# The gate product of a mixture of experts with its weights stationary and the tokens moving

## The diff under test

The gate's weights (8 columns) become the stationary operand and the tokens the moving one, in two parts: columns 0 to 373 of `at` into bank 6, ahead of the transposes of tiles 3 and 4, and columns 374 to 625 into bank 7 behind them. The result has 8 rows. ScalarE copies each part to `gate_rows` in SBUF: the first ahead of its casts of weight pieces 0 and 1, the second ahead of those of pieces 2 and 3. TensorE turns the rows back by five transposes into columns 384 to 423 of bank 7, after the first half of the shared expert's first step, and the exponential reads them there.

```diff
--- before.py
+++ after.py
@@ -40,6 +40,7 @@
 CELLS = 128 * 3072
 NEG_W = 1024
 PARTS = ((0, 112), (112, 125))
+GATE_COLS = ((0, 3 * P - 1), (3 * P - 1, N + 1))
 ROW_PARTS = (((0, 128),),) * 4 + (PARTS,)
 HEADS1 = 8
 DH1 = D // HEADS1
@@ -168,6 +169,7 @@
         hid_t, hid_rows, raw4, raw5, y_sb = zone([("hid_t", [128, 2, IC, CAP], F32R), ("hid_rows", [128, INTER], F32),
                                                    ("raw4", [128, PIECE], F32), ("raw5", [128, PIECE], F32), ("y_sb", [128, D], F32)])
         sb("zone_d", [128, T * N + 4 * D], F32)
+        _, gate_rows = zone([("under_gate", [128, PIECE], F32), ("gate_rows", [8, TP], F32)])
         raw3, xg = zone([("raw3", [128, PIECE], F32), ("xg", [128, D], F32)])
 
         _, slot_hot, entries = zone([("under_hot", [128, PIECE], F32), ("slot_hot", [P, 2 * T, 128], F32), ("entries", [P, 2 * T, NB, 3], F32)])
@@ -276,6 +278,7 @@
         mixr_done = sem("mixr_done")
         mixo_done = sem("mixo_done")
         xagain_loaded = sem("xagain_loaded")
+        gate_part, gate_moved = sem("gate_part"), sem("gate_moved")
         gate_full, gate_exp, gate_done = sem("gate_full"), sem("gate_exp"), sem("gate_done")
         gw_hi, gw_lo = sem("gw_hi"), sem("gw_lo")
         eraw_loaded = [sem(f"eraw_loaded{i}") for i in range(6)]
@@ -863,12 +866,16 @@
             dense(1)
 
 
+            act.wait_ge(gate_part, 1)
+            act.copy(gate_rows[:, 0:3 * P - 1], ps[0:8, 6, 0:3 * P - 1]).then_inc(gate_moved, 1)
             split_hi(None, (0, 1))
             transposed_hi(3, 3)
             transposed_hi(3, 4)
+            act.wait_ge(gate_part, 2)
+            act.copy(gate_rows[:, 3 * P - 1:TP], ps[0:8, 7, 0:2 * P + 2]).then_inc(gate_moved, 1)
             split_hi(None, (2, 3))
             act.wait_ge(gate_full, 1)
-            act.activation(gate_s[:, :, :], ps[0:P, 7, 0:T * 8].rearrange("p (t e) -> p t e", t=T), ACT.Exp,
+            act.activation(gate_s[:, :, :], ps[0:P, 7, 384:384 + T * 8].rearrange("p (t e) -> p t e", t=T), ACT.Exp,
                            scale=-1.0).then_inc(gate_exp, 1)
 
 
@@ -1687,21 +1694,26 @@
             pe.wait_ge(mm_used, 50)
             dense(1)
 
-            def gate_product(t):
-                pe.wait_ge(tr_lo, 3 * T + t + 1)
+            def gate_product(n):
+                a, b_ = GATE_COLS[n]
+                pe.wait_ge(tr_lo, 3 * T + (3, T)[n])
                 for k in range(KC):
-                    last = mm3(ps[0:P, 7, t * 8:(t + 1) * 8], lambda s: at[:, s, k, t * P:(t + 1) * P],
-                               lambda s: (gate_w_hi, gate_w_lo)[s][:, k, :], k == 0, k == KC - 1)
-                return last
-
-            transposes(3, 3, xf)
+                    last = mm3(ps[0:8, 6 + n, 0:b_ - a], lambda s: (gate_w_hi, gate_w_lo)[s][:, k, :],
+                               lambda s: at[:, s, k, a:b_], k == 0, k == KC - 1)
+                last.then_inc(gate_part, 1)
+
+            def gate_columns():
+                for t in range(T):
+                    pe.wait_ge(gate_moved, 1 if t < 2 else 2)
+                    last = pe.transpose(ps[0:P, 7, 384 + t * 8:392 + t * 8], gate_rows[:, t * P:(t + 1) * P], ident[0:8, 0:8])
+                last.then_inc(gate_full, 1)
+
             pe.wait_ge(gw_lo, 1)
             pe.wait_ge(elu_max[1], 4)
-            for t in range(3):
-                gate_product(t)
+            gate_product(0)
+            transposes(3, 3, xf)
             transposes(3, 4, xf)
-            gate_product(3)
-            gate_product(4).then_inc(gate_full, 1)
+            gate_product(1)
 
 
             w13 = [[we[:, 2 * m + s, :].rearrange("p (k i) -> p k i", i=INTER) for s in range(2)] for m in range(2)]
@@ -1715,6 +1727,8 @@
                 if j >= 2:
                     pe.wait_ge(hid_f, j - 1)
                 for m in range(2):
+                    if (j, m) == (0, 1):
+                        gate_columns()
                     for n, (a, b_) in enumerate(((0, 314), (314, TP))):
                         bank = 4 * (j % 2) + 2 * m + n
                         if j == 2 and bank == 3:
```

## The program it belongs to

```python
def _gate(x2, gate_weight, gate_bias):           # x2: (625, 768), gate_weight: (8, 768)
    scores = jax.nn.sigmoid(x2 @ gate_weight.T)
    s = scores + gate_bias
    ...                                          # best two of four groups, best two experts in them
    _, idx = lax.top_k(masked, TOPK)
    w = jnp.take_along_axis(scores, idx, axis=1)
    w = w / (w.sum(-1, keepdims=True) + 1e-06) * ROUTE_SCALE
    return (w, idx)

x = x + gnn(xn, src, dst) + mix(xn)
xf = _layernorm(x)
weights, indices = _gate(xf, gate_weight, gate_bias)
h = silu(xf @ w1[e].T) * (xf @ w3[e].T)           # 8 routed experts, inner width 512
y = sum over the two experts of a token of cw * (h @ w2[e].T)
z = (silu(xf @ sw1.T) * (xf @ sw3.T)) @ sw2.T     # the shared expert, all tokens
return x + y + z
```

## The kernel as it stood

| | |
|---|---|
| median of 3 runs | 1355.69 us (1349.91 to 1360.41) |
| profiled execution | 1358.63 us, span 1356.6 us |
| PE / PEld busy | 1052.7 us (78%) / 871.2 us (64%) |
| DVE busy | 938.6 us (69%) |
| ACT busy | 605.8 us (45%) |
| POOL busy | 582.1 us (43%) |
| granted TensorE clock, mean | 0.862 |
| gate product | 1034.8 to 1054.9 us of the span |

### Profiler output for the unedited kernel

How to read it: one execution, slowest core, us unless ns; L and a number is a source line. 1 busy time by engine, 2 the same in 40 slices (tenths; PEclk the granted TensorE clock), 3 DMA queues, 4 the chain that set the end, 5 groups by cost and what they waited for, 6 DMA issues and landing times.

```text
span 1356.6 us, 16309 instructions
## 1 busy us (share of the span) xinstructions
PE 1052.7 (78%) x5539; PEld 871.2 (64%) x5539; DVE 938.6 (69%) x1818; ACT 605.8 (45%) x820; POOL 582.1 (43%) x581
## 2 busy tenths in 40 slices
PE   5966755555551978998999999818897998999992
PEld 5964433333331977997778787706656997888882
DVE  6549888888885997444444445474557656999994
ACT  4106555555554987100443434411145224777770
POOL 1026777777771000015777777776200000333330
PEclk9998577877776888897899999957996899999995
DMA  9956777777765420357777767758403027999995
GB/s 339 372 187 185 208 209 212 211 208 211 209 204 228 175 71 13 107 163 232 225 231 235 228 203 209 256 166 230 131 1 127 1 105 306 398 402 399 402 357 195
DMA packets 84664, 289.93 MB, mean 214 GB/s; under 512 B 15737, under 2 KB 37535, under 8 KB 83955
## 3 DMA queue, kind: packets, MB, share of 16 engines
q0 software_dynamic: 34464, 143.72, 35.1%
q1 hardware_dynamic: 46642, 131.15, 26.5%
q10 hardware_dynamic: 3488, 14.16, 2.6%
HBM read 257.37 MB, written 31.62 MB: 213 GB/s over the span
## 4 chain that ended last, share of the span: by engine, by line
PE 38%; POOL 31%; issue 12%; DVE 10%; DMA 6%; ACT 3%; SPq 0%; DVEq 0%; POOLq 0%; ACTq 0%
POOL dense_logits L598 10%; PE ps L1509 10%; POOL ring_s L586 10%; PE ps L1510 10%; PE ps L1511 10%; POOL ring_d L592 10%; DMA ring_d<-table_dst,dst_i 3%; PE ps L1606 3%; PE ps L1590 1%; PE ps L1540 1%; ACT de L755 1%; DMA y_in<-y_rows 1%; DVE tree L1169 1%; DVE tree L1171 1%; PE ps L1763 1%
## 5 line engine op out<-in xcount | busy, mean ns | idle before, releaser
L586 POOL DMA_INDIRECT ring_s<-table_src,src_i x168 | 171.6, 1022 | 317.3 <-DVE fd_stage L974 249.6
L1569 PE MATMUL ps<-hot_s,hot_d 128*125 128x512 f16 (+1 forms) x840 | 181.0, 381 | 139.8 <-ACT hot_d L717 133.0
L1569 PEld LDWEIGHTS ps<-hot_s,hot_d 128*125 128x125 f16 x840 | 115.3, 178 | 205.7 <-DVE hot_s L1055 147.0
L598 POOL DMA_INDIRECT dense_logits<-logits,cell_i x168 | 174.6, 1039 | 54.4 <-issue 50.6
L592 POOL DMA_INDIRECT ring_d<-table_dst,dst_i x168 | 164.5, 979 | 76.4 <-issue 50.6
L1102 DVE SCALAR_TENSOR_TENSOR ring_d<-ring_s,ps 128x768 f32<-128x768 f32 x84 | 80.1, 953 | 148.4 <-DMA ring_d<-table_dst,dst_i 148.3
L726 ACT COPY ps<-ring_d 128x480 f32<-128x480 f32 x84 | 47.3, 563 | 175.1 <-DMA ring_d<-table_dst,dst_i 167.7
L1509 PE MATMUL ps<-wp,at 128*125 128x384 f32 x300 | 107.1, 357 | 11.5 <-issue 4.4
L626 POOL COPY gather_i<-lst 128x1 int32 (+1 forms) x16 | 7.4, 465 | 233.6 <-DVE lst L1429 141.9
L1511 PE MATMUL ps<-wp,at 128*125 128x384 f32 x300 | 104.6, 349 | 0.0
L1510 PE MATMUL ps<-wp,at 128*125 128x384 f32 x300 | 104.6, 349 | 0.0
(11 more groups left out here) (257 smaller groups left out, 2546.6 us busy)
## 6 DMA issues: line engine op xcount, KB each, us to landing
eraw<-in_moe_w_dram SPq DMA_DIRECT2D x50, 768.0 KB, 6.8
raw<-in_moe_w_dram SPq DMA_DIRECT2D x44, 768.0 KB, 7.2
dense_logits<-neg ACTq DMA_DIRECT2D x1, 12288.0 KB, 40.8
mix_w<-in_qkv_wT_dram SPq DMA_DIRECT2D x18, 384.0 KB, 5.6
dl_a<-dense_logits SPq DMA_DIRECT2D x2, 2500.0 KB, 9.4
dl_b<-dense_logits SPq DMA_DIRECT2D x2, 2500.0 KB, 10.0
y_in<-y_rows SPq DMA_DIRECT2D x4, 768.0 KB, 6.5
ring_s<-table_src,src_i POOLq DMA_INDIRECT x168, 4.3
```

The lines of the kernel that those rows point to most:

```text
L586: pool.indirect_dma_start(out=ring_s[p, j, 0:WL[l]], out_offset=None, in_=table_src[l], in_offset=bass.IndirectOffsetOnAxis(ap=src_i[p, t: ...
L598: pool.indirect_dma_start(out=dense_logits[l], out_offset=bass.IndirectOffsetOnAxis(ap=cell_i[p, t:t + 1], axis=0), in_=logits[p, t, 0:HL[ ...
L1569: last = pe.matmul(ps[0:P, b, o:o + s1 - s0], hot_d[:, j, c * P:(c + 1) * P], hot_s[:, j, s0:s1], start=start and (n <= 5 or n == 9), stop ...
```

## On the chip

The edit cost 0.71% of the run time.

The kernel became slower: a median of 1364.93 us (1357.68 to 1377.42, 15 runs) against 1355.77 us (1349.87 to 1361.67, 15 runs). The ratio is 1.0071, with a 95% interval of 1.0051 to 1.0091, that is +9.6 us (+6.9 to +12.3). The profiled execution has a span of 1365.5 us, 1356.6 before.

What follows compares the result with a forecast made beforehand. The shared expert's start was taken to be bound by its weight pieces, which the change delays. Later expert start (5 us, or about 3) and gate result (1.5) gave +3 to +7, likeliest +5.5: 1361 us, 8 in 10 between 1354 and 1367.

Steps and rivals of the forecast that it cites:

- the expert's later start: At the shared expert's start: weight casts and subtractions wait behind the gate's parts, so it starts near 1060, 5 us later.
- the gate's later result: Behind the expert's start: gate rows reach ScalarE after 36 expert products, about 8 us behind; about 1.5 us more shows.
- a clock term: At the shared expert's start: half clock costs about 2 us in both kernels.
- the 20 us of gate product on TensorE were not there to win: Before the shared expert: it also waits for weight pieces ending at 1053.3, so at most 1.5 us is free.
- a rising clock: In the gate products: if the clock rises there, the expert starts about 3 us later instead of 5.
- The rival cause: Before the expert: TensorE's order, tile 3 transposes behind the first gate part and 12 us idle, sets its start; no chance given.

## Looking back

### Why the prediction was right, and where it was off

The prediction said 1361 us, 1354 to 1367, a little slower. The kernel took 1364.93 us against 1355.77, a ratio of 1.0071 (1.0051 to 1.0091). The direction held, and so did the two terms behind its likeliest +5.5 us, the expert's later start and the gate's later result: they measured 5.6 together. The whole, +9.6 us, is more, and the likeliest value lies below its interval (+6.9 to +12.3): 1.5 us came from a clock term that the prediction had at nothing, and some 2.6 us lie outside the part of the kernel that it reasoned about; the interval is too wide to tell whether they are more than scatter.

**The main cause.** The change made ScalarE copy each part of the gate product out of PSUM ahead of casting the shared expert's weight pieces. So the casts, the subtractions of VectorE behind them, and the expert's first product wait for the gate product, whose result none of them needs. Counted from VectorE's first operation on the last attention tile (the mark), the expert started at 34.5 us instead of 29.9. With the two copies moved behind the casts, and nothing else altered but that all five transposes wait for both copies, it started at 25.4 us, and the kernel took 1347.93 us, a ratio to the kernel before of 0.9938 (0.9917 to 0.9959). TensorE's 12.1 us of waiting ahead of the first part stayed as it was. So the cause is shown: one move of two copies of 0.46 and 0.36 us turned a loss of 0.7% into a gain of 0.6%.

**That the 20 us of gate product on TensorE were not there to win: held for this order.** The prediction read that the shared expert's weight pieces were ready only 1.5 us before the expert started. The gate product fell from 20 us to 5.0 and 3.9 us, and TensorE waited for the pieces instead: 5.3 us of idle time ahead of the expert, ended by VectorE's subtraction.

**That the expert would start about 5 us later: it was 4.6 us.** The steps of this term met the trace. The products of 374 columns went by in 5.0 us (5.5 expected), as the clock rose towards their end, and those of 252 columns in 3.9 us (3.8 expected) at a granted clock of 0.50; the first casts began 6.2 us later relative to the mark. Two of its sums are slightly off, without consequence: 4.5 us for 18 products of 314 columns scale to 5.4 us for 374, not 5.5, and a product that ends at 1043.5, a copy of 0.4 and two casts of 2.83 lead to 1046.7, not 1046.9. And its two terms, 5 and 1.5 us, add up to 6.5, or to 4.5 with the 3 us that it gave for a rising clock; its 5.5 lies between.

**That the gate's result, turned back after 36 expert products, would show with about 1.5 us: 1.0 us.** The gate's exponential, the first to read the result, stood 42.1 us behind the mark against 30.1: 4.6 of these 12 us are the expert's own later start, 7.4 are the new place. VectorE, which had idled 6.35 us before it read the tokens' places in the experts' lists, used all of that and was 1.0 us late; in the changed kernel it read them without any idle time:

```profile
1086.38 0.19 DVE L1385 COPY place<-ps 125x40 f32<-125x40 f32 x1
```

From the expert's first product to its fourth and last step of 128 hidden units the kernel took 37.5 us, 36.5 before. With the five transposes put ahead of the expert this fell to 36.2 us. The kernel then took 1362.35 us, ratio 1.0052 (1.0027 to 1.0076), which does not differ from the changed kernel's beyond the intervals. So this was the smaller part of the loss.

**What was mis-sized: the clock's term.** The prediction took the clock's cost as equal in both kernels, at the expert's start only. There it was nearly so: the first 18 products took 4.5 us before and 4.2 us in the changed kernel. But in the first 4.3 us of the expert's fourth step the granted clock was 0.62, 1.00 before, with some twelve products about 0.26 us apart instead of 0.15, and the time from the step's start to VectorE's reading of the experts' lists grew from 12.9 to 14.4 us, +1.5. The three terms, 4.6 + 1.0 + 1.5, make up, but for rounding, the 7.0 us by which the stretch from the mark to the first gathered tokens of the routed jobs grew. Granted clock around the step's start, kernel before and changed kernel, each from its own profile; the changed kernel's window begins 0.45 us ahead of the step (stretch, length, then busy time of TensorE's products and loads, VectorE, ScalarE and GpSimd, the clock, DMA share and GB/s):

```profile
1091.40:1095.70 4.30, 4.29 (x29) 4.30 (x30) 2.41 (x4) 2.07 (x4) 0.00 (x0) 1.00 0.51 213
```

```profile
1098.90:1103.20 4.30, 3.85 (x16) 3.85 (x17) 2.74 (x6) 2.08 (x4) 0.00 (x0) 0.60 0.91 375
```

TensorE had waited 3.18 us ahead of it, 2.48 us before. The length of that wait doesn't settle it: with the new form and all the order of before around it, TensorE waited 2.50 us and ran the first 4.3 us at 0.50. With only the five transposes moved ahead of the expert it also waited 2.50 us, and the clock fell 1.6 us after the step had begun. What decides it in a given run stays open, and with one profile of each kernel it is not shown that the change caused this 1.5 us.

**What the prediction did not see.** It named 1.5 us as the most that could be had unless the splits of the weights (casts and subtractions) moved forward, and took it that the change moves them back. It did not see that the shorter product by itself moves the last two forward. With all the order of before and only the new form, the expert started 5.2 us earlier than before and the kernel took 1348.03 us, ratio 0.9935 (0.9912 to 0.9958). The old gate product held TensorE for three tiles before it came to the transposes of the last token tile (tile 4), and behind those, in ScalarE's order, stood the last two weight casts. ScalarE's timeline in the kernel before shows that wait:

```profile
1047.71 0.79 ACT L684 CAST at<-ps 128x750 fp32r<-128x750 f32 x1 [6.89 <-PE ps L1527]
1048.39 1.48 ACT L861 CAST we<-eraw 128x1536 fp32r<-128x1536 f32 x1
1049.77 1.48 ACT L861 CAST we<-raw 128x1536 fp32r<-128x1536 f32 x1
```

With the new form in the old order the same wait is 3.15 us:

```profile
1045.15 0.79 ACT L687 CAST at<-ps 128x750 fp32r<-128x750 f32 x1 [3.15 <-PE ps L1534]
```

These 3.7 us, and the 1.5 us by which the old product outlasted the last subtraction, are the 5.2 us by which the expert started earlier: the gate product's real cost in the kernel before, out of its 20 us.

**The rival cause**, TensorE's own order with its 12 us of idle time ahead of the first part, was tried and fell: with the fourth token tile's transposes (tile 3) put back ahead of the first gate part and ScalarE's order left as changed, the 12.1 us wait became 7.9 and 2.6 us, the expert started at 34.7 us behind the mark against 34.5 without that edit, and the kernel took 1363.35 us, ratio 1.0058 (1.0031 to 1.0084).

**What stays open.** The whole kernel moved by more than the stretch from the mark to the first job's tokens did: +9.6 us (6.9 to 12.3) against +7.0 for the change, -8.4 us (5.6 to 11.2 faster) against -3.5 with the copies moved, and -8.8 us (5.7 to 11.9 faster) against -4.4 with the new form in the old order. The first lies within the interval, the other two 2.1 and 1.3 us outside. The time from the first job's tokens to the end was 228.8 us before and 228.3, 226.4 and 230.3 us in those three profiles (one of each kernel), which does not account for it; the mark itself lay anywhere from 1018.7 to 1027.3 us in the six profiles, in stages that the edits do not touch. No run here tells why.

### What to carry to other kernels

When a result is moved to a cheaper engine form, look at where the new evacuating copy stands in the program of the engine that does it: everything behind it in that engine's order now waits for the product. Put such a copy behind work that others wait for and that doesn't need it. And the price of a long product on TensorE is not its length but what stands behind it: here shortening 20 us of matmuls to about 7.5 (5.2 and 2.3 us, with the new form in the old order) brought the next stage forward by 5.2 us, 3.7 of them because ScalarE waited less for the transposes after the first three tiles' products.

### What the runs showed of the hardware that was not expected

TensorE's clock did not rise while the old gate product ran. Its 90 products of 8 moving columns, with six transposes among them, followed one another without a gap for 20 us, and the granted clock was 0.50 (1.2 GHz) all the while; it rose 4.3 us into the expert's products of 314 columns. Window of the kernel before:

```profile
1034.80:1054.89 20.09, 20.09 (x98) 20.09 (x97) 12.40 (x13) 8.53 (x8) 0.00 (x0) 0.50 0.35 112
```

In the changed kernel the clock rose 4.0 us into the first part: the spacing of the 374-column products fell from 0.31 to 0.17 us at 1044.4. It was 0.50 again in the second part, behind 5.8 us of idle time. In the two kernels with the copies behind the casts, where only 2.05 and 1.85 us lay idle ahead of the second part, it was 1.00 through the second part and the expert's first 4.3 us. The Trainium skill, in "TensorE: Matmul & The Clock Gate", section "Part 1: The HAM clock gate (the "warmup" mystery)", says that "the default state is throttled, and activity releases the throttle", and that the point of the rise varies between runs. The rises behind activity in the new form agree with it; the 20 us at 0.50 show that a TensorE busy by the profile is not by itself enough.

The clock can also fall after TensorE is back at work. Ahead of the expert's fourth step TensorE idled 2.5 us in three kernels (2.48, 2.50 and 2.50 us). In the kernel before the clock stayed at 1.00; with the new form in the old order it was 0.50 for the step's first 4.3 us; and with only the five transposes moved it fell 1.6 us into the step, between two products.

A product of 8 moving columns on 125 stationary ones went by every 0.21 us at half clock, the same as a product of 252 moving columns on 8 stationary ones (3.9 us for 18). So the moving columns did not set the pace of the old form. The weight loads were busy for all of its 20.09 us, and for 2.2 us of the 4.0 us window over the second part of the new form, so the load of 125 columns is the likely limit; no run varied it alone.
